# A bias row's product over all 128 rows, one unit's gates a turn later, and the last experts' products in another order

### Which function is being tuned?

```python
q, k, v = x @ Wq.T + bq, x @ Wk.T + bk, x @ Wv.T + bv        # 16 heads of 8
key_scores = x @ Wks + bks
_, top_k_idx = jax.lax.top_k(masked, k_val)                  # causal, k_val = 64
logits = jnp.einsum('bhtd,bhtkd->bhtk', q, sparse_k) * scale
probs = jax.nn.softmax(logits, axis=-1)
out = jnp.einsum('bhtk,bhtkd->bhtd', probs, sparse_v)
x = _layernorm(x + out @ Wo.T + bo)
logits = xt @ gate_w.T
scores = jax.nn.softmax(logits, axis=1)
top_scores, sel = jax.lax.top_k(scores, TOP_K)               # 2 of 8
# routed: silu(g*x @ w1[e]) * (g*x @ w3[e]) @ w2[e], where g is the token's score
# shared: silu(x @ w1s) * (x @ w3s) @ w2s
x = _layernorm(x + shared + routed)
```

### Which lines change?

There are five edits. The bias row's product takes 128 rows in place of one, of which 127 are zero in one operand. Q's weights are permuted by ScalarE ahead of the copy of `bq`, and one product of zeros is added before the queries' product. Unit 0's gates move from turn 13 to turns 14 and 15: the logits of the gates go behind the subtraction of the maxima at turn 13, into another PSUM bank, the comparison and rank to turn 14, the weighing and the turning of the gates to turn 15; the residual of turn 14 goes to turn 15. In the experts' part `turn_gates(1)` stands behind `down(5)` and not ahead of it, and the first product of the last expert stands ahead of the second product of the one before it.

```diff
--- before.py
+++ after.py
@@ -130,8 +130,8 @@
         ident_bf, negid_bf, seen_bf = tables["ident_bf"], tables["negid_bf"], tables["seen_bf"]
         future_bf, minus_same_bf, mask0 = tables["future_bf"], tables["minus_same_bf"], tables["mask0"]
         still = sb("still", [P, 512], BF16)
-        ones_row = sb("ones_row", [1, P])
-        rows_in_sb = sb("rows_in_sb", [1, C + KVS])
+        ones_row = sb("ones_row", [P, P])
+        rows_in_sb = sb("rows_in_sb", [P, C + KVS])
         bq_row = sb("bq_row", [1, C])
         too_many = sb("too_many", [P, 1])
         ones_head = sb("ones_head", [P, GRP, 32])
@@ -245,6 +245,7 @@
         q_ready, kt_ready, exp_done = sem("q_ready"), sem("kt_ready"), sem("exp_done")
         qlo_ready, maxmask_ready = sem("qlo_ready"), sem("maxmask_ready")
         bq_row_ready, bq_done, bq_ready = sem("bq_row_ready"), sem("bq_done"), sem("bq_ready")
+        rows_zeroed = sem("rows_zeroed")
         rows_in, qbd_zeroed, wq_ready, wkvs_ready = sem("rows_in"), sem("qbd_zeroed"), sem("wq_ready"), sem("wkvs_ready")
         bias_ready, bias_new_zeroed, bias_new_ready = sem("bias_ready"), sem("bias_new_zeroed"), sem("bias_new_ready")
 
@@ -289,7 +290,7 @@
 
         SCALED_BY_DVE = (N_UP - 1,)
 
-        WARM = (8, 1, 3, 4, 3)
+        WARM = (8, 1, 3, 4, 3, 1)
 
         def wait(eng, s, count):
 
@@ -339,7 +340,7 @@
             return bank_kv[0] if u == 0 else bank_m
 
         def logit_bank(u):
-            return turned_bank(u)
+            return bank_kv[1] if u == 0 else bank_m
 
         def banks_of(n):
 
@@ -364,8 +365,9 @@
         @block.sync
         def _(sp):
             sp.dma_start(xt_sb[:, 0, :], x_t[0]).then_inc(xt_in[0], 16)
-            sp.dma_start(rows_in_sb[:, C:C + KVS], b_kvs).then_inc(rows_in, 16)
-            sp.dma_start(rows_in_sb[:, 0:C], bq.rearrange("c o -> o c")).then_inc(rows_in, 16)
+            sp.wait_ge(rows_zeroed, 1)
+            sp.dma_start(rows_in_sb[0:1, C:C + KVS], b_kvs).then_inc(rows_in, 16)
+            sp.dma_start(rows_in_sb[0:1, 0:C], bq.rearrange("c o -> o c")).then_inc(rows_in, 16)
             sp.dma_start(table[:, 0:n_early], consts[:, 0:n_early]).then_inc(table_in, 16)
             sp.dma_start(xt_sb[:, 1, :], x_t[1]).then_inc(xt_in[1], 16)
             sp.wait_ge(qbd_zeroed, ZEROING)
@@ -415,6 +417,7 @@
 
         @block.gpsimd
         def _(pool):
+            pool.memset(rows_in_sb[:, C:C + KVS], 0.0).then_inc(rows_zeroed, 1)
             pool.memset(minus_half[:], -0.5).then_inc(half_set, 1)
             pool.memset(eps[:], EPS).then_inc(half_set, 1)
             pool.memset(too_many[:], -(KEEP - 0.5) * BIG).then_inc(half_set, 1)
@@ -506,7 +509,7 @@
                 if i == 11:
                     inverse_deviation(0, 0, mv_ready, UT, var_done, rstd_ready)
                     shift1(0)
-                if i == 13:
+                if i == 14:
                     gates_compare(0)
                 if i < TURNS:
                     max_less_mask(i)
@@ -554,7 +557,7 @@
 
             def turn_bq():
                 pe.wait_ge(bq_row_ready, 1)
-                mm(bank_b[0][:, 0:1], bq_row[:], ones_row[:, 0:1]).then_inc(bq_done, 1)
+                mm(bank_b[0][:, 0:1], bq_row[:], ones_row[0:1, 0:1]).then_inc(bq_done, 1)
 
             def queries(s):
                 pe.wait_ge(xt_in[s], 16)
@@ -703,6 +706,7 @@
             def gate_logits(u):
                 if u == 0:
                     pe.wait_ge(x1t_ready, u + 1)
+                    pe.wait_ge(mask_ready, nth(SEQS - 1, NCAND))
                 else:
                     use_bank_m(lsub_ready, u + 1)
                 pe.wait_ge(weights_in, 16)
@@ -769,6 +773,7 @@
             pe.wait_ge(wkvs_ready, 1)
             project(0, 1)
             turn_bq()
+            stay(bank_a[0], WARM[5])
             pe.wait_ge(wq_ready, 1)
             queries(0)
             pe.wait_ge(table_in, 16)
@@ -781,8 +786,6 @@
                     turn(s1, k1 + 2)
                 def between():
 
-                    if i == 13:
-                        gate_logits(0)
                     if k < NCAND:
                         count(s, k + 1)
                     pe.wait_ge(tiles_done, HALVES + 2 * HALVES * i if i < TURNS else 2 * HALVES * TURNS)
@@ -808,7 +811,9 @@
                     stay(bank_o, WARM[4])
                 if i == 12:
                     turn_x1(0)
-                if i == 14:
+                if i == 13:
+                    gate_logits(0)
+                if i == 15:
                     turn_gates(0)
                 if i >= 2:
                     values(i - 2)
@@ -820,17 +825,21 @@
             up(1, 1)
             down(0)
             project_out(1, TILES - 1)
-            for n in range(2, N_UP):
+            for n in range(2, N_UP - 1):
                 up(n, 0)
                 if n == 4:
                     turn_x1(1)
-                if n == 7:
-                    turn_gates(1)
                 if n > 2:
                     down(n - 2)
                 if n == 4:
                     gate_logits(1)
+                if n == 7:
+                    turn_gates(1)
+                if n == N_UP - 2:
+                    up(N_UP - 1, 0)
                 up(n, 1)
+            down(N_UP - 3)
+            up(N_UP - 1, 1)
             down(N_UP - 2)
             down(N_UP - 1)
 
@@ -845,14 +854,14 @@
             act.wait_ge(wk_in, 16)
             act.activation(in_rows(wkvs_sb[:, 0:C]), by_head_dim(wk_in_sb[:]), ACT.Copy).then_inc(wkvs_ready, 1)
             act.wait_ge(rows_in, 32)
-            act.activation(in_rows(bq_row[:]), by_head_dim(rows_in_sb[:, 0:C]), ACT.Copy).then_inc(bq_row_ready, 1)
+            act.activation(in_rows(bq_row[:]), by_head_dim(rows_in_sb[0:1, 0:C]), ACT.Copy).then_inc(bq_row_ready, 1)
             act.wait_ge(bias_done, 1)
             act.activation(in_rows(bias_all[:, 0:C]), by_head_dim(bank_b[1][:, 0:C]), ACT.Copy).then_inc(bias_ready, 1)
             act.activation(bias_all[:, C:KVS], bank_b[1][:, C:KVS], ACT.Copy).then_inc(bias_ready, 1)
+            act.wait_ge(wq_in, 16)
+            act.activation(in_rows(wq_sb[:]), by_head_dim(wq_in_sb[:]), ACT.Copy).then_inc(wq_ready, 1)
             act.wait_ge(bq_done, 1)
             act.activation(bq_sb[:], bank_b[0][:, 0:1], ACT.Copy).then_inc(bq_ready, 1)
-            act.wait_ge(wq_in, 16)
-            act.activation(in_rows(wq_sb[:]), by_head_dim(wq_in_sb[:]), ACT.Copy).then_inc(wq_ready, 1)
 
             def rough_queries(s):
                 act.wait_ge(q_done, s + 1)
@@ -1126,7 +1135,7 @@
                 ins.then_inc(gate_step, 1)
                 dve.wait_ge(gate_step, GATE_STEPS * u + at_)
 
-            def gates_rank(u):
+            def gates_better(u):
 
                 if u == 0:
                     dve.wait_ge(ahead_ready, 1)
@@ -1135,12 +1144,16 @@
                     other, own = lexp[:].unsqueeze(2).to_broadcast(over_ee), lexp[:].unsqueeze(3).to_broadcast(over_ee)
                     dve.tensor_tensor(ahead_by[:], other, own, ALU.subtract).then_inc(ahead_ready, 1)
                     dve.wait_ge(ahead_ready, u + 1)
-                gate_chain(u, dve.tensor_tensor(better[:].rearrange("p t e f -> p t (e f)"), ahead_by[:].rearrange("p t e f -> p t (e f)"),
-                                                tables["tie_at"].unsqueeze(1).to_broadcast([P, UT, EXPERTS ** 2]), ALU.is_gt), 2)
-                gate_chain(u, dve.tensor_reduce(rank8[:], better[:], AX_X, ALU.add), 3)
+                dve.tensor_tensor(better[:].rearrange("p t e f -> p t (e f)"), ahead_by[:].rearrange("p t e f -> p t (e f)"),
+                                  tables["tie_at"].unsqueeze(1).to_broadcast([P, UT, EXPERTS ** 2]), ALU.is_gt).then_inc(gate_step, 1)
+
+            def gates_rank(u):
+                dve.wait_ge(gate_step, GATE_STEPS * u + 2)
+                dve.tensor_reduce(rank8[:], better[:], AX_X, ALU.add).then_inc(gate_step, 1)
 
             def gates_weigh(u):
 
+                dve.wait_ge(gate_step, GATE_STEPS * u + 3)
                 gate_chain(u, dve.tensor_reduce(lsum[:], lexp[:], AX_X, ALU.add), 4)
                 gate_chain(u, dve.reciprocal(linv[:], lsum[:]), 5)
                 gate_chain(u, dve.scalar_tensor_tensor(picked[:], rank8[:], 1.5, lexp[:], ALU.is_lt, ALU.mult), 6)
@@ -1194,13 +1207,14 @@
                     normalise(i - 3)
                 if i in (2, 3):
                     weigh(i - 2)
-                if i == 13:
-                    gates_shift(0)
+                if i == 14:
+                    gates_better(0)
+                if i == 15:
+                    gates_weigh(0)
                 if i < TURNS:
                     maxima(i)
-                if i == 13:
+                if i == 14:
                     gates_rank(0)
-                    gates_weigh(0)
                 if i == 0:
                     split_keys(0, 1)
                     spread_hi(0)
@@ -1215,9 +1229,14 @@
                 if i == 0:
                     split_q(1)
```

(8 more changed lines are left out.)

### What did one profiled run look like?

One profiled execution on the slowest core, in us unless ns is written; L12 is line 12 of the kernel. 1 busy time (PEld: TensorE's weight loads), 2 busy tenths in 40 slices (PEclk: granted clock), 3 DMA queues, 4 the chain that ended last, 5 costly groups with the idle time before them and its releaser, 6 DMA issues.

```text
span 141.7 us, 4807 instructions; the slowest of 8 cores (136.7 to 141.7 us)
## 1 busy us (share of the span) xinstructions
PE 125.8 (89%) x1971; PEld 91.8 (65%) x1971; DVE 102.4 (72%) x257; ACT 58.8 (41%) x130; POOL 87.6 (62%) x109
## 2 busy tenths in 40 slices
PE   6989999987999999998882999999998999999630
PEld 2343456565776677766761787778976989888420
DVE  6335998886999779985699452485598448769971
ACT  3315455524455555569341135237934312231101
POOL 8933688677795699896993550066536525585231
PEclk9999999999999999999999559999999999999997
DMA  3801635642012222311000080034322403334102
GB/s 108 191 17 24 137 68 113 133 95 61 13 55 60 60 60 36 91 22 41 5 5 0 9 145 8 5 75 145 77 74 79 153 25 123 97 128 111 37 0 74
DMA packets 12888, 9.77 MB, mean 69 GB/s; under 512 B 6578, under 2 KB 10420, under 8 KB 12868
## 3 DMA queue, kind: packets, MB, share of 16 engines
q1 hardware_dynamic: 12292, 9.22, 25.7%
q10 hardware_dynamic: 576, 0.26, 0.8%
HBM read 7.77 MB, written 0.56 MB: 59 GB/s over the span
## 4 chain that ended last, share of the span: by engine, by line
PE 59%; DVE 21%; issue 9%; POOL 5%; ACT 4%; POOLq 1%; DVEq 0%; ACTq 0%
PE bank_b L541 18%; PE bank_a L541 12%; PE bank_kv L541 12%; PE bank_o L541 11%; DVE rowmax L1038 3%; PE bank_m L541 2%; DVE qbd_bf L1169 2%; DVE gated L1157 2%; PE bank_kv L579 2%; POOL qbd_bf L489 2%; DVE better L1138 2%; DVE rden L1044 1%; POOL maxmask L449 1%; DVE kt_lo L1009 1%; DVE kvs L1020 1%
## 5 line engine op out<-in xcount | busy, mean ns | idle before, releaser
L449 POOL TENSOR_TENSOR maxmask<-rowmax,mask 128x512 bf16<-128x512 f32 x28 | 28.7, 1045 | 13.7 <-PE bank_b L541 7.2
L489 POOL TENSOR_TENSOR qbd_bf<-qbd_bf,gate_b 128x512 f32<-128x512 f32 x15 | 19.8, 1321 | 24.6 <-ACT qbd_bf L924 24.5
L881 ACT ACTIVATE probs<-bank_b 128x512 f32<-128x512 f32 x32 | 17.4, 596 | 14.3 <-PE bank_b L541 14.3
L1038 DVE TENSOR_REDUCE rowmax<-bank_a 128x4 f32<-128x512 f32 x32 | 20.5, 681 | 2.8 <-PE bank_a L541 2.5
L924 ACT ACTIVATE qbd_bf<-gated 128x512 f32<-128x512 f32 x16 | 10.1, 630 | 24.4 <-DVE gated L1157 24.3
L541 PE MATMUL bank_b<-qbd_hl,kt_hi 32*128 32x256 f32 x128 | 16.9, 343 | 0.8 <-issue 0.4
L541 PEld LDWEIGHTS bank_kv<-w_sb,qbd_bf 128*128 128x128 f32 x108 | 14.3, 191 | 3.9 <-DVE qbd_bf L1169 2.9
L541 PE MATMUL bank_kv<-w_sb,qbd_bf 128*128 128x128 f32 x108 | 15.5, 279 | 1.3 <-DVE qbd_bf L1169 1.2
L541 PEld LDWEIGHTS bank_b<-qbd_hl,kt_hi 32*128 32x128 f32 x128 | 10.2, 194 | 5.9 <-issue 2.8
L1044 DVE RECIPROCAL rden<-bank_o 128x64 f32<-128x64 f32 x16 | 8.8, 549 | 5.4 <-PE bank_o L541 5.4
L541 PE MATMUL bank_a<-q_hl,w_hi 128*128 128x512 f32 x36 | 12.0, 414 | 0.0
(11 more groups left out here) (151 smaller groups left out, 289.0 us busy)
## 6 DMA issues: line engine op xcount, KB each, us to landing
gate_b<-gate_dram SPq DMA_DIRECT2D x16, 256.0 KB, 3.2
gate_b<-in_w SPq DMA_DIRECT2D x6, 192.0 KB, 3.4
qbd_hl<-q_hl SPq DMA_DIRECT2D x8, 112.0 KB, 2.3
w_sb<-in_w SPq DMA_DIRECT2D x3, 192.0 KB, 2.7
xt_sb<-in_x_t SPq DMA_DIRECT2D x2, 256.0 KB, 4.9
xn_sb<-in_x SPq DMA_DIRECT2D x2, 256.0 KB, 5.8
table<-in_consts SPq DMA_DIRECT2D x1, 386.0 KB, 6.0
out_y<-xn_sb SPq DMA_DIRECT2D x3, 128.0 KB, 1.8
```

The lines of the kernel that those rows point to most:

```text
L449: pool.tensor_tensor(maxmask[:, i % 2, g], rowmax[:, i % 2, g].unsqueeze(2).to_broadcast([P, PAIRS, P]), mask_of(s, k).unsqueeze(1).to_bro ...
L489: pool.tensor_tensor(silu_g[:, n % 2, :], silu_g[:, n % 2, :], gate_of(n), ALU.mult).then_inc(scaled_ready, 1)
L881: act.activation(probs[:, i % 2, PER_BANK * g:PER_BANK * (g + 1)].rearrange("p h q -> p (h q)"), bank_b[g][:], ACT.Exp, scale=SCALE).then_ ...
L1038: dve.tensor_reduce(rowmax[:, i % 2, g], bank_a[g][:].rearrange("p (a j) -> p a j", a=PAIRS), AX_X, ALU.max).then_inc(max_ready, 1)
```

### What were the times without the change?

| | |
|---|---|
| time, median of 3 runs | 144.46 us (143.24 to 144.75) |
| the profiled execution's own time | 143.5 us |
| its span, slowest core (core 7) | 141.7 us |
| spans of the eight cores | 136.7 to 141.7 us |
| busy on the slowest core | TensorE 125.8, VectorE 102.4, GpSimd 87.6, ScalarE 58.8 us |
| mean granted TensorE clock, slowest core | 0.969 of full speed |

### What did the forecast say?

The prediction put the main loss at turn 14, where TensorE waits for VectorE's division behind unit 0's gates. Terms 3.2 - 1.0 + 2.0 + 0.2 = 4.4 us took 144.46 to about 140.0 us, range 137.2 to 142.6.

### Did it help?

Change in run time: -4.3%.

The kernel after takes 138.04 us (median of 4 runs, 137.37 to 142.35), the kernel before 143.98 us beside it (4 runs, 143.24 to 144.75). The ratio is 0.957, with a 95% interval from 0.949 to 0.964: faster by about 6.3 us, or 4.3%.

What follows compares the result with a forecast made beforehand.

Steps and rivals of the forecast that it cites:

- three terms: Gates' move at turns 14 and 15: 3.2 us idle time gained, 1.0 us given back, 2.0 us gained from the clock.
- The idle time at turn 14: Start of turn 14: TensorE's 3.16 us wait for VectorE's division behind unit 0's gates should go.
- What is given back at turn 15: Turn 15: weighing the gates, 2.2 us, stands ahead of the maxima and TensorE waits for the gates; 1.0 us lost, estimated.
- The lower clock: About 8 us behind turn 14's idle time, granted clock 0.55 and 0.60: 2.0 of 3.3 us counted as gain.
- The start: Queries' product no longer waits 0.57 us for weights, one product of zeros is added: about 0.2 us gained.
- the way to a slower kernel: Idle time only moves to turn 15, clock falls there, gates reach the experts later: about 145.5 us; no separate chance given.
- The end: Last expert's product: no gain, since VectorE normalises other tiles for 1.58 us, till 131.9 us, before taking it.

### Why was the prediction right, and where its terms were off?

I forecast 140.0 us and a range of 137.2 to 142.6 us, from 144.46 us. The measured 138.04 us lies in the range. The direction was right, the gain of 4.4 us was too small by about 2 us, and it was made up of other terms. Between the slowest cores the move of the gates, for which I had 4.2 us in three terms, brought 3.3 us; the start, for which I had 0.2 us, brought 2.7 us; and 0.9 us were lost elsewhere, for which I had no term. That the errors partly cancel, and that the range was wide enough for the rest, is luck.

**The main cause.** The kernel became faster by 4.3% for two reasons. First, unit 0's gates no longer hold up the output projection of turn 14: with the gates' move alone the kernel took 0.981 (0.975 to 0.987) of the time before. Second, with the bias row's product over 128 rows TensorE runs the first queries' product at its full rate on every core: with that alone the kernel took 0.990 (0.980 to 0.999) of the time before, and with the whole change but this one edit 0.980 (0.972 to 0.987), against 0.957. So in the time of the slowest core the two are of about the same size, 1.9% for the gates alone and 2.3% for the rows on top of the other edits. In the mean span of all cores, which leaves out which core happens to be slowest, the gates alone gained 3.7 us (139.6 to 135.9 us, means of 6 and 4 runs) and the 128 rows alone 1.9 us (139.6 to 137.8 us, the latter of 2 runs), so there the gates are the larger part. The rows help only the cores that were late at the start, and the slowest core before was one of them.

**The idle time at turn 14: right.** I said that TensorE waits 3.16 us at turn 14 for VectorE's division, which stood behind the gates, and that this goes. It went: on the slowest core after, the projection starts at once behind the product before it.

**What is given back at turn 15: about right.** I counted 1.0 us, because the weighing of the gates now stands ahead of turn 15's maxima. The measure is the stretch from ScalarE's copy of unit 0's turned x1 to the first expert product, in which turns 14 and 15 lie. VectorE's two last steps of the gates, which I took as 2.2 us, take 0.23 and 1.19 us, because the first of them no longer meets an instruction of GpSimd. With the clock held at full speed by products of zeros in the idle time, this stretch took 18.4 us, and with the gates moved 16.4 us on five of eight cores. So the 3.2 us less what is given back were 2.0 us, and I had 2.2. TensorE's wait for the gates at turn 15 is 0.67 us on the slowest core.

**The lower clock: right in its mechanism, mis-sized.** I counted 2.0 us for the lower clock behind the idle time. The products of zeros in the idle time, which change nothing else, showed 2.9 us on the core that was slowest before (21.3 to 18.4 us) and 1.4 to 5.5 us over the eight cores. But a part came back: after the change three cores still go to a granted clock of 0.74 to 0.84 in the 8 us of turn 15 and behind it, and take 17.9 to 18.0 us for that stretch and not 16.4. I had named as the way to a slower kernel that the idle time only moves to turn 15 and the clock falls there; a milder form of this took place on three cores and cost them 1.5 us. So the term was 2.9 - 1.5 = 1.4 us between the slowest cores.

The Trainium skill says in "TensorE: Matmul & The Clock Gate", in Part 1, that half the rate is the default state and that activity lifts it. This trace agrees: eight products of zeros take 3.59 us at the start and twelve of the same shape 2.75 us at turn 14, and keeping TensorE busy through 2.75 of the 3.3 us keeps the clock at 1.00.

**The start: the step that failed.** I priced the product over 128 rows at nothing, since it "is as long as before", and the whole start at about 0.2 us, for the earlier weights. The first is true of its own duration on a core that is still at the low rate (1.22 us with one row, 1.16 us with 128), and 0.2 us is what the earlier weights gave on such a core (on top of the 128 rows they didn't show: the first maximum came at 10.7 to 11.5 us without them and at 10.6 to 11.4 us with them). But I priced the product by itself and did not ask what it does to TensorE's rate behind it. The clue was in the row that I quoted: a queries' product of 2.07 us, for a shape that other cores ran in 1.12 us. With the 128 rows alone, all eight cores ran it in 1.12 or 1.13 us, and the first maximum began by 11.5 us everywhere, before at 10.7 to 14.1. With the earlier weights and the added product of zeros alone, seven cores still took 1.90 to 2.08 us. With one row some cores never reached the full rate by then, and others reached it and lost it again ahead of the queries' product; with 128 rows every core ran it at the full rate. Between the slowest cores this is 2.7 us (13.9 to 11.2), and it is the term that was missing. Why the rows of one product decide this wasn't shown.

**The end: right, a little worse.** I said that the new order of the experts' products gains nothing, because VectorE normalises other tiles for 1.58 us at the end. It still does, for 1.58 us. With the experts' order put back the stretch from the first expert product to the end took 53.9 to 54.3 us, with the new order 54.3 us where no transfer is late. The cost lies at unit 1's gates, which now stand behind a product that waits 1.08 us for VectorE, and not at the end.

**What is given back elsewhere.** I had no term for it. After the first expert product begins, the kernel after is slower by 0.1 to 1.6 us on every core. The experts start earlier, but the gates are no earlier: from ScalarE's copy of the gate rows to the first expert product there are 3.8 to 4.9 us after, 7.5 to 11.5 us before. The gates' transfers therefore have less lead. These are VectorE's waits for them from 78 to 135 us, in the view of the waits: the sum in us, how often, and the longest; core 0 before,

```profile
DVE gated L1157 <- DMA gate_b<-gate_dram: 0.3, 1, 0.3
```

and core 0 after.

```profile
DVE gated L1170 <- DMA gate_b<-gate_dram: 8.7, 8, 1.6
```

On that core the stretch from the first expert product to the end is 55.7 us, 1.6 us longer than before. On the slowest core after it is longer by 0.5 us; its waits sum to 6.6 us, and how the 0.5 us divides between them and the experts' order isn't shown. That the shorter lead brings the waits isn't shown either. With the old place of the gates such waits reached 5.6 us in the kernel before, and 9.1 us with the products of zeros at turn 14. With the new place and the shortest lead, 3.8 us, they summed to 0.7 us or less on 14 of 23 cores.

**The sum.** Between the slowest cores it is then 2.0 us of idle time less what turn 15 takes, 1.4 us of clock, and 2.7 us of the start, together 6.1 us, less 0.5 us behind the first expert product and 0.4 us between the first maximum and the copy of x1: 5.2 us, where the profiled spans differ by 5.0 us.

### What carries over to other kernels?

When a product is added, moved or reshaped near the start or near an idle stretch, ask what it does to TensorE's rate behind it, and compare durations of equal shapes between cores before pricing it by its own length: here one row or 128 rows in a product of the same length decided over 2.7 us between the slowest cores. A serial chain of small VectorE steps is best put behind whatever TensorE needs next from VectorE, and its worth is the idle time plus the lower clock behind it, less what the chain holds up at its new place; the lower clock was the larger part on some cores (up to 5.5 us, against 2.0). The slowest of eight cores makes the time, so look at the span of each stage on every core and not only at the slowest core's page.

### What did the runs show of the hardware that was not expected?

**A product over one row does not do for TensorE's rate what one over 128 rows does, though 127 of them are zero.** Behind the product over one row the queries' product took 1.13 us or less on 8 of 40 cores, behind the one over 128 rows on 24 of 24. Its own length hardly differs (1.22 and 1.16 us at the low rate). With one row, a core that had just run a product at the full rate took 2.08 us for the queries' product behind 0.57 us of idle time; with 128 rows one took 1.12 us behind 1.40 us of idle time. Twelve products of zeros in both operands also held the clock at 1.00 at turn 14. So here the values didn't matter, and the number of rows did. No other number of rows was tried.

**One stall at a fixed place of TensorE's list.** Between 30 and 34 us some cores of every kernel have TensorE stand still for 0.8 to 2.5 us with no wait that the profile shows (`issue` in the rows). Here are core 2 after, then core 6 before.

```profile
31.67 0.22 PE L544 MATMUL bank_b<-table,maxmask 128*128 128x128 bf16 x1 [2.21 <-issue]
```

```profile
31.96 0.38 PE L541 MATMUL bank_kv<-wkvs_sb,xt_sb 128*64 128x257 f32 x1 [1.31 <-issue]
```

In the first it falls ahead of the last of eight equal products, in the second ahead of the next product. In all kernels that have the one added product of zeros at the start it is at the first place, and in those that don't it is at the second, so the place goes by the count of instructions and not by time: in the traces 698 or 699 products and weight loads stand ahead of it, in every kernel. It was 1.1 to 2.2 us on five cores of the kernel after (2 to 6), and 1.3 and 0.8 us on two cores of the kernel before (6 and 7). With one row put back in the whole change, core 2 stood still for 2.48 us, and the clock fell behind it:

```profile
28.00:32.00 4.00, 2.71 (x69) 1.88 (x58) 3.51 (x10) 1.41 (x4) 3.09 (x5) 1.00 0.24 67
32.00:36.00 4.00, 2.47 (x65) 1.73 (x68) 1.07 (x5) 0.60 (x1) 3.07 (x4) 0.75 0.25 76
36.00:40.00 4.00, 4.00 (x66) 2.60 (x62) 2.27 (x5) 1.90 (x5) 1.02 (x3) 0.83 0.02 4
```

That core took 55.7 us from the first maximum to the copy of x1, where cores that don't stand still take 51.7. So it is one source of the scatter between cores and runs. The Trainium skill says in "Runtime: NRT & Kernel Launch", in "Instruction fetch mechanics", that an engine's instructions are refilled in blocks of 16 KiB by a queue of its own, mostly hidden. A late refill would stand at a fixed count of instructions, as this does, and the page after lists a queue of instructions with 16 packets and 0.26 MB; that the stall is such a refill wasn't shown.

**A step of VectorE that is long only beside GpSimd.** On the slowest cores `picked`, a step of unit 0's gates, took 0.99 us before and 0.23 us after, `better` 0.94 and 0.43, `gate` 1.19 in both. Beside each long one an instruction of GpSimd runs, and `gate` ends when GpSimd's `x_lo` does. This is that instruction on the slowest core after (the row names it by the tile whose memory it takes, `q_hl`):

```profile
74.78 1.27 POOL L497 TENSOR_TENSOR q_hl<-xt_sb,q_hl 128x512 fp32r<-128x512 f32 x1
```

It ends at 76.05 us, and `gate`, begun at 74.91 us, at 76.10 us. The Trainium skill says in "SBUF — State Buffer", in "SBUF: two separate sides", that the two engines share a pair of ports which one holds for a whole instruction; the trace agrees with that.
